# Attention in a perceiver block: exponentials kept in PSUM, conversions and a weight product placed elsewhere

**Profiler page.** The page is one execution under the profiler, slowest core; times in us unless marked ns, Lnnn a source line. Parts: engine busy times, 40 slices in busy tenths (PEclk is TensorE's granted clock), DMA queues, the critical chain, the costliest instruction groups (busy, mean ns, idle before and its releaser), DMA issues.

```text
span 95.9 us, 1786 instructions; the slowest of 8 cores (94.4 to 95.9 us)
## 1 busy us (share of the span) xinstructions
PE 86.6 (90%) x641; PEld 72.1 (75%) x641; DVE 63.8 (67%) x152; ACT 57.3 (60%) x137; POOL 37.5 (39%) x53
## 2 busy tenths in 40 slices
PE   4978699968999959999999999989989999999980
PEld 1327688947899959999979875554759878999960
DVE  1360295598987749889967625579799952781861
ACT  5200260856578599986999903349999912833720
POOL 3000389980532799992000340089850720000000
PEclk9999999999999999999999999999999999999999
DMA  1499999999999657710000000000000000000001
GB/s 43 59 333 265 320 289 301 364 356 322 238 346 338 159 47 194 280 62 7 0 0 0 0 0 0 0 0 0 0 7 0 3 0 0 0 7 0 0 0 55
DMA packets 4168, 10.54 MB, mean 110 GB/s; under 512 B 576, under 2 KB 1472, under 8 KB 3648
## 3 DMA queue, kind: packets, MB, share of 16 engines
q1 hardware_dynamic: 4160, 10.43, 36.2%
HBM read 10.30 MB, written 0.13 MB: 109 GB/s over the span
## 4 chain that ended last, share of the span: by engine, by line
PE 73%; DVE 12%; DMA 6%; issue 3%; ACT 3%; SPq 0%; DVEq 0%
PE ps L409 24%; PE ps L701 8%; DMA wq<-in_wq 6%; PE ps L401 6%; PE ps L626 5%; PE ps L402 5%; PE ps L494 4%; DVE qk_lo L985 4%; PE ps L608 4%; PE ps L536 4%; PE ps L727 3%; PE ps L642 3%; DVE terms L1109 2%; DVE probs L1001 2%; PE ps L478 2%
## 5 line engine op out<-in xcount | busy, mean ns | idle before, releaser
L761 ACT ACTIVATE probs<-ps,neg_max 128x257 f32<-128x257 f32 x16 | 7.7, 481 | 6.7 <-DVE neg_max L992 6.7
L1018 DVE SCALAR_TENSOR_TENSOR zT<-last_probs,rows,ps 128x256 f32<-128x256 f32 x16 | 7.0, 477 | 3.5 <-PE ps L409 3.5
L752 ACT CAST qk_hi<-ps 128x512 fp32r<-128x512 f32 x8 | 4.1, 603 | 6.9 <-PE ps L451 6.9
L409 PE MATMUL ps<-pT_hi,ctx_hi 128*128 128x256 f32 x32 | 6.7, 290 | 1.4 <-issue 1.4
L416 PE MATMUL ps<-idle 128*128 128x512 bf16 x19 | 6.8, 488 | 1.2 <-DVE idle L935 1.2
L626 PE MATMUL ps<-driven,tri_b 128*128 128x256 f32 x32 | 7.5, 381 | 0.5 <-DVE driven L1102 0.5
L701 PE MATMUL ps<-h,w 128*128 128x256 f32 x64 | 7.6, 278 | 0.0
L701 PEld LDWEIGHTS ps<-h,w 128*128 128x128 f32 x64 | 7.4, 188 | 0.1
L626 PEld LDWEIGHTS ps<-driven,tri_b 128*128 128x128 f32 x32 | 5.9, 190 | 2.0 <-issue 1.3
L409 PE MATMUL ps<-ctxT_hi,qk_hi 128*128 128x258 f32 x32 | 7.2, 306 | 0.2 <-DVE qk_lo L985 0.2
L1008 DVE TENSOR_TENSOR pT_lo<-ps,pT_hi 128x256 fp32r<-128x256 f32 x16 | 6.0, 416 | 1.6 <-ACT pT_hi L771 1.5
(11 more groups left out here) (163 smaller groups left out, 230.5 us busy)
## 6 DMA issues: line engine op xcount, KB each, us to landing
ctxT_raw<-in_ctxT SPq DMA_DIRECT2D x4, 258.0 KB, 10.2
wq<-in_wq SPq DMA_DIRECT2D x2, 512.0 KB, 7.7
wkT<-in_wk SPq DMA_DIRECT2D x2, 512.0 KB, 8.2
ctx_raw<-in_ctx SPq DMA_DIRECT2D x4, 256.0 KB, 11.2
wv<-in_wv SPq DMA_DIRECT2D x1, 1024.0 KB, 13.5
wo<-in_wo SPq DMA_DIRECT2D x1, 1024.0 KB, 16.6
k<-in_k SPq DMA_DIRECT2D x1, 1024.0 KB, 18.6
a_rows<-in_a_rows SPq DMA_DIRECT2D x1, 1024.0 KB, 10.7
```

Source lines behind the costliest of these rows:

```text
L409: last = pe.matmul(dst, lhs[i](k), rhs[j](k), start=(n == 0), stop=(n == 5))
L761: last = act.activation(probs[u % PB][:, gi, 0:SK], bank(2 * (u % 2) + gi, SK), ACT.Exp, bias=neg_max[:, u % PB, gi:gi + 1], accum_out=row ...
L1018: last = dve.scalar_tensor_tensor(zT[:, c, half * H // 2:(half + 1) * H // 2, b * L:(b + 1) * L], last_probs[u % 2][:].rearrange("p (h q) ...
```

**Starting point.**

| what | before |
|---|---|
| time, median of 3 runs (range) | 97.74 us (97.64 to 97.89) |
| the profiled execution's own time | 97.71 us |
| its span on the slowest core (all cores) | 95.9 us (94.4 to 95.9) |
| PE (TensorE matmul) busy | 86.6 us, 90% of the span |
| DVE (VectorE) busy | 63.8 us, 67% |
| ACT (ScalarE) busy | 57.3 us, 60% |
| POOL (GpSimd) busy | 37.5 us, 39% |
| chain of waits, by engine | PE 73%, DVE 12%, DMA 6%, issue 3%, ACT 3% |

**Reference program.**

```python
x = x + xattn(layernorm(x), ctx, ctx)     # q, k, v: 16 heads of 64; softmax over 257 keys; @ Wo + bo
x = x + scan(layernorm(x))                # delta = softplus((x @ W_x[:, :64]) @ W_dt + b_dt), 16 states
x = x + ffn(layernorm(x))                 # w = where(k, 1, -1) for k0 (512x1024), k1 (1024x1024), k2 (1024x256)
```

**Patch.** The exponentials overwrite the scores in PSUM. One VectorE operation for a unit then multiplies both banks by the inverse sums and writes the probabilities to SBUF, and the scores of the next unit but one wait for it. The rounding of the context's last blocks goes from ScalarE to GpSimd. Of k1's 8 blocks ScalarE converts 4 instead of 5, beginning at unit 4 instead of 3, and GpSimd the other 4. The projection's matmuls are issued in three parts: 2 before the last weighted context, 2 behind it, 4 behind the second values. Delta's weight product moves behind the projection, two fillers go, the matmul of b_out moves, and the copy of the turned x1 goes from ScalarE to VectorE.

```diff
             by_channel_low(2)
             context_high(ctx_raw, ctx_hi, 1, "ctx")
             by_key_low(1)
+            context_high(ctxT_raw, ctxT_hi, 3, "ctxT")
             by_channel_low(3)
-            by_key_low(2)
-            by_key_low(3)
+            for b in range(2, TB):
+                context_high(ctx_raw, ctx_hi, b, "ctx")
+                by_key_low(b)
             pool.wait_ge(sig["ident_ready"], 1)
             pool.wait_ge(sig["a_ready"], 1)
             pool.wait_ge(sig["ctx_lo"], TB)
...
             pool.wait_ge(sig["k1_in"], 16)
             pool.wait_ge(sig["qk_summed"], PAIRS)
             pool.wait_ge(sig["sign_ready"], 2)
-            for c in range(FC - 3, FC):
+            for c in range(FC // 2, FC):
                 second_weights(c)
             pool.wait_ge(sig["bo_in"], 16)
             pool.tensor_tensor(xb[:], x_in, bo[:], ALU.add).then_inc(sig["xb_ready"], 1)
...
                 if half == 0:
                     pe.wait_ge(sig["ctxT_lo"], b + 1)
                 if u >= 2:
-                    pe.wait_ge(sig["exp_done"], u - 1)
+                    pe.wait_ge(sig["probs_ready"], u - 1)
                 if u == 2:
                     pe.wait_ge(sig["last_ready"], 1)
                 for gi in range(2):
...
                     if pair % 2:
                         last.then_inc(sig["o_summed"], 1)
 
-            def project(half):
-                for c in range(4 * half, 4 * half + 4):
-                    if c % 4 == 0:
-                        pe.wait_ge(sig["oT_ready"], half + 1)
+            def project(first, end):
+                for c in range(first, end):
+                    if c == 0:
+                        pe.wait_ge(sig["oT_ready"], 1)
+                    if c == 4:
+                        pe.wait_ge(sig["oT_ready"], 2)
                     if c == 6:
-                        pe.wait_ge(sig["oT_ready"], half + 2)
+                        pe.wait_ge(sig["oT_ready"], 3)
                     last = pe.matmul(bank(2, D), oT[:, c, :], wo[:, c, :], start=(c == 0), stop=(c == PAIRS - 1))
-                if half:
+                if end == PAIRS:
                     last.then_inc(sig["attn_summed"], 1)
 
             queries(0)
...
             turn_probs(UNITS - 1)
             weighted_context(UNITS - 2)
 
+            pe.wait_ge(sig["wo_in"], 16)
+            project(0, 2)
+            weighted_context(UNITS - 1)
+            project(2, 4)
+            values(1)
+            project(4, PAIRS)
+
             pe.wait_ge(sig["wxd_c_ready"], 1)
             pe.wait_ge(sig["wdt_in"], 16)
             for c in range(DC):
                 last = pe.matmul(bank(3, D, c * D), wxd_c[:, c * P:(c + 1) * P], wdt[:], start=True, stop=True)
             last.then_inc(sig["wc_summed"], 1)
 
-            weighted_context(UNITS - 1)
-            pe.wait_ge(sig["wo_in"], 16)
-            project(0)
-            values(1)
-            project(1)
-
-            pe.wait_ge(sig["ones_set"], 1)
-            pe.wait_ge(sig["bout_in"], 16)
-            pe.matmul(bank(7, D), ones[:], bout[0:1, :], start=True, stop=False)
-            keep_awake(1, 1)
             pe.wait_ge(sig["x1_ready"], 1)
             for c in range(DC):
                 last = pe.transpose(bank(0, P, c * P), x1[:, c * P:(c + 1) * P], ident)
             last.then_inc(sig["x1_turned"], 1)
-            pe.matmul(bank(7, D), ident, x1[:], start=False, stop=False).then_inc(sig["skip_summed"], 1)
+            pe.matmul(bank(7, D), ident, x1[:], start=True, stop=False)
             pe.wait_ge(sig["wc_ready"], 1)
             pe.wait_ge(sig["x1T2_ready"], 1)
             two(bank(6, D), lambda k: x1T[:, k, :], lambda k: wc[:, k, :]).then_inc(sig["dt_summed"], 1)
...
                 last = pe.transpose(bank(0, P, c * P), xn2[:, c * P:(c + 1) * P], ident)
             last.then_inc(sig["xn2_turned"], 1)
             pe.matmul(bank(3, D), ident, xn2[:], start=True, stop=True).then_inc(sig["xn2_laid"], 1)
-            keep_awake(WARM[3], 1)
+            pe.wait_ge(sig["ones_set"], 1)
+            pe.wait_ge(sig["bout_in"], 16)
+            pe.matmul(bank(7, D), ones[:], bout[0:1, :], start=False, stop=False).then_inc(sig["skip_summed"], 1)
             pe.wait_ge(sig["wx_in"], 16)
             pe.wait_ge(sig["xn2T_ready"], 1)
             two(bank(5, 2 * NS), lambda k: xn2T[:, k, :], lambda k: wx_bc[:, k, :]).then_inc(sig["bc_summed"], 1)
...
             def exponentials(u, gi):
                 if gi == 0:
                     act.wait_ge(sig["max_ready"], u + 1)
-                    if u >= PB:
-                        act.wait_ge(sig["last_turned"], u - PB + 1)
-                last = act.activation(probs[u % PB][:, gi, 0:SK], bank(2 * (u % 2) + gi, SK), ACT.Exp,
+                last = act.activation(bank(2 * (u % 2) + gi, SK), bank(2 * (u % 2) + gi, SK), ACT.Exp,
                                       bias=neg_max[:, u % PB, gi:gi + 1], accum_out=row_sum[:, u % PB, gi:gi + 1])
                 if gi == 1:
                     last.then_inc(sig["exp_done"], 1)
...
             probs_high(0)
             exponentials(1, 0)
             exponentials(1, 1)
-            by_channel_high(3)
             for s in range(2, UNITS):
                 exponentials(s, 0)
                 probs_high(s - 1)
                 exponentials(s, 1)
                 last_probabilities(s - 1)
-                if 2 <= s < TB:
-                    by_key_high(s)
-                if s == 3:
+                if s == TB:
                     act.wait_ge(sig["k1_in"], 16)
                     act.wait_ge(sig["qk_summed"], PAIRS)
                     act.wait_ge(sig["sign_ready"], 2)
-                if s >= 3:
-                    second_weights(s - 3)
+                if s >= TB:
+                    second_weights(s - TB)
                 if s == 3:
                     act.wait_ge(sig["wxd_in"], 16)
                     act.activation(wxd_c[:], wxdT[:], ACT.Copy, scale=-1.0 / D, accum_out=wxd_mean[:]) \
...
                     .then_inc(sig["wout_c_ready"], 1)
             act.wait_ge(sig["bout_mean"], 1)
             act.activation(bout_c[:], bout[:], ACT.Identity, bias=bout_mean[:]).then_inc(sig["bout_c_ready"], 1)
+            act.wait_ge(sig["a_rows_in"], 16)
+            act.activation(a_rows[:], a_rows[:], ACT.Exp).then_inc(sig["a_rows_ready"], 1)
             act.wait_ge(sig["wc_summed"], 1)
             act.copy(wc[:].rearrange("p c n -> p (c n)"), bank(3)).then_inc(sig["wc_ready"], 1)
-            act.wait_ge(sig["a_rows_in"], 16)
-            act.activation(a_rows[:], a_rows[:], ACT.Exp).then_inc(sig["a_rows_ready"], 1)
-            act.wait_ge(sig["x1_turned"], 1)
-            act.copy(x1T[:].rearrange("p c n -> p (c n)"), bank(0, D)).then_inc(sig["x1T2_ready"], 1)
             act.wait_ge(sig["var2_ready"], 1)
             act.activation(lnv[:, 1:2], mv[:, 1, 1:2], ACT.Ln, bias=eps[:, 0:1]).then_inc(sig["ln2_ready"], 1)
             act.wait_ge(sig["ln2_ready"], 1)
...
                 dve.wait_ge(sig["exp_done"], u + 1)
                 dve.reciprocal(inv_sum[:, u % PB, :], row_sum[:, u % PB, :]).then_inc(sig["inv_ready"], 1)
                 dve.wait_ge(sig["inv_ready"], u + 1)
-                for gi in range(2):
-                    last = dve.tensor_scalar(probs[u % PB][:, gi, 0:SK], probs[u % PB][:, gi, 0:SK],
-                                             inv_sum[:, u % PB, gi:gi + 1], None, ALU.mult)
-                last.then_inc(sig["probs_ready"], 1)
+                if u >= PB:
+                    dve.wait_ge(sig["last_turned"], u - PB + 1)
+                dve.tensor_tensor(probs[u % PB][:, :, 0:SK], ps[:, 2 * (u % 2):2 * (u % 2) + 2, 0:SK],
+                                  spread(inv_sum[:, u % PB, :], 2, SK), ALU.mult).then_inc(sig["probs_ready"], 1)
 
             def probs_low(u):
                 for k in range(KC):
...
             dve.tensor_tensor(x1[:], bank(2, D), xb[:], ALU.add).then_inc(sig["x1_ready"], 1)
             dve.wait_ge(sig["x1_ready"], 1)
             statistics(1, x1[:])
+            dve.wait_ge(sig["x1_turned"], 1)
+            dve.tensor_copy(x1T[:].rearrange("p c n -> p (c n)"), bank(0, D)).then_inc(sig["x1T2_ready"], 1)
             dve.wait_ge(sig["rstd2_ready"], 1)
             dve.tensor_scalar(xn2[:], x1[:], mv[:, 1, 0:1], rstd[:, 1:2], ALU.subtract, ALU.mult) \
                 .then_inc(sig["xn2_ready"], 1)
```

More of the change, by code:

```diff
@@ L56 @@
 eps_set ones_set idle_set xb_ready a_ready a_rows_ready diag_ready wout_mean wout_c_ready bout_mean bout_c_ready diag_d_ready wc_summed wc_ready
-ctxT_hi_pool ctxT_hi_act ctxT_lo ctx_hi_pool ctx_hi_act ctx_lo
+ctxT_hi ctxT_lo ctx_hi ctx_lo
 stats1_ready var1_ready ln1_ready rstd1_ready xn1_ready x1T_turned x1T_ready q_summed bq_ready q_ready qk_summed qk_hi qk_lo
@@ L308, in _, with context_low @@
             pool.memset(ones[:], 1.0).then_inc(sig["ones_set"], 1)
[L310 to L315, removed]
+            def context_low(raw, hi, lo, b, name):
```

(11 more changed lines are left out.)

**Forecast.** TensorE was taken to set the pace through the attention and projection; gains of 0.9 + 1.0 + 0.7 = 2.6 us off 97.74 us, less a little for newly uncovered waits, gave 95.3 us, range 94.6 to 96.5.

**After the run.** New time over old: 0.9863, so faster.

| | before | changed |
|---|---|---|
| time, median of 6 runs each (range) | 97.81 us (97.19 to 98.35) | 96.41 us (96.14 to 96.70) |
| ratio to before (95% interval) | 1 | 0.9863 (0.9834 to 0.9892) |
| the profiled execution's own time | 97.71 us | 96.46 us |
| its span on the slowest core (all cores) | 95.9 us (94.4 to 95.9) | 94.4 us (92.5 to 94.4) |
| PE, DVE, ACT, POOL busy on that core | 86.6, 63.8, 57.3, 37.5 us | 86.5, 63.0, 54.7, 39.9 us |

A forecast was written before the change was run, and what follows sets the result against it.

The forecast's parts named there:

- First step: Start of the attention: one normalisation pass over both PSUM score banks takes about 0.67 us, not 1.64; about 0.9 us gained.
- the sum: The three gains on TensorE's chain added up: 0.9 + 1.0 + 0.7 = 2.6 us.
- Second step: TensorE's idle 1.02 us at 34.88: converting k1 a unit later, once it has landed, returns the whole 1.0 us.
- Third step: Around the last weighted context: delta's weight product goes into the wait for x1, the projection is split; net 0.7 us.
- the last key's sums: Behind the projection's first half of about 0.87 us: sums of 0.87 us and a hand-over; about 0.15 to 0.2 us shows.
- the way of x1: After the second values: the weight product's copy and x1's copy on VectorE finish some 0.1 us later than x1's copy before.
- waits behind the removed ones: On TensorE's chain: waits that come up once others are removed; a little taken off the 2.6 us for them.
- the scores' new wait for the probabilities: In the attention loop: costs nothing, as TensorE already waits for the normalised probabilities when it turns them.
- exponentials in PSUM don't stretch the loop: Steady loop; opposite case: PSUM collisions or 0.5 us more in each of six units, 98.1 us; slower given 0.04.

**Why the prediction was nearly right, and where it missed.**

The kernel took 96.41 us, inside the forecast range of 94.6 to 96.5 and faster as forecast, but at its upper end: 1.4 us were won, not 2.4. The main cause of what was won: TensorE no longer waits for VectorE's first normalisations nor for the load of k1. With either put back alone the gain shrinks: with the exponentials in SBUF the ratio to before was 0.992, where the changed kernel had 0.986 and, on another chip, 0.981, and TensorE needed 0.87 us more up to the first turned probabilities and 0.89 us more in the loop behind; with k1's conversion put back a unit earlier, TensorE idled 1.15 to 1.75 us on each of seven cores. These don't add up to the gain, since putting one back uncovers or lengthens waits that the others had set.

- First step, that one pass from PSUM takes about 0.67 us in place of 1.64 and the start gains 0.9 us: it took 0.69 us. On the slowest core the stage fell by 0.95 us, over eight cores by 0.65 us on average, since the old multiplications took 0.98 us on a core where GpSimd was at a rounding of 0.7 us, and 1.64 where it was at a subtraction of 1.3 us. The mechanism held; the size was that of the slowest core. The pass also ended a wait that the sum did not have, of 0.21 to 0.23 us for the seventh unit's probabilities on four cores. VectorE's multiplications from SBUF to SBUF are held up by GpSimd's operations beside them. The Trainium skill, "SBUF — State Buffer", section "SBUF: two separate sides", says that a shared pair of ports goes to GpSimd or to VectorE (there in a two-port mode, or with two inputs in SBUF) as an exclusive lock for a whole instruction; 0.62 us alone against up to 2.09 us beside GpSimd agrees.
- Second step, that moving k1's conversion a unit later returns 1.0 us: the stage of the loop fell by 1.51 us on the slowest core and by 0.87 us on average. The idle time near 34 us is gone; five cores had had 0.29 to 1.02 us of it, the slowest most, and three none. The mechanism held, and again the size was the slowest core's; what else the loop gained, 0.2 to 0.3 us on the three cores without that idle time, was not in the sum and wasn't traced.
- Third step, that delta's weight product and the split projection bring 0.7 us net: mis-sized, the term that failed. It measured 0.37 us in the traces of before and changed and 0.40 us with the old order put back. The forecast let "about 0.15 to 0.2 us" of the last key's sums show, and put the way of x1 "some 0.1 us later"; of the product's 1.06 us its own terms leave 0.76 to 0.81. In fact the product had filled VectorE's sums ahead of the last weighted context almost exactly, and two projection matmuls fill them no faster: the gain up to the second values was 0.69 us, so 0.37 us shows. And x1's way became 0.32 us longer. The forecast put the product into the wait for x1 at no cost, but there it takes 1.06 us where the matmul of b_out and a filler had taken 0.85, so that x1 is turned 0.21 us later; the 0.1 us forecast is the other part, 0.11 us from there on.
- Missing from the sum: a wait that comes up because TensorE is earlier. The forecast took less than 0.2 us off for waits behind the removed ones and named none. A block of instructions (TensorE's, by inference from its stops) landed too late on some cores, while the 1 MB load of a_rows was under way, and TensorE stopped for 1.16 us on the core that ended last, 0.89 us on another, in the middle of the first values. Before, TensorE came there 1.2 us later on average, 2.6 us on the slowest core, and the block had landed by 40.4 us on every core; no core stopped. The load itself was issued 6.6 us earlier than before on the slowest core (26.3 us in place of 32.9), since GpSimd now does all the rounding of the context and no longer waits for ScalarE's. With a_rows held back until the first values were done no core stopped, and the time on the same chip was 95.56 us against 96.13, a ratio to before of 0.974 (0.970 to 0.979) against 0.981 (0.977 to 0.985).
- That the scores' new wait for the probabilities costs nothing, and that exponentials in PSUM don't stretch the loop: both held; the loop's stage is the same on all cores within 0.05 us, TensorE has no idle stretch of over 0.15 us in it, and an exponential takes 457 ns in place of 481.

So the shortfall against the sum of 2.6 us has two parts. The stop is the largest that a run isolates: 0.57 us on the chip where both kernels ran. There the changed kernel had won 1.9 us. The other part is the size of the terms: read as averages over the cores, the three gave 1.9 us, 0.3 us of the difference in the third. With a_rows held back the gain was 2.6% on one chip and 2.1% (1.6 to 2.6) on the other, and the sum stood for 2.7%. That the time still fell into the range owes something to its width: its upper end is 0.1 us away.

What stays open is how much of the stop is owed to TensorE being early and how much to the load being issued early. With k1's conversion put back, or with the exponentials in SBUF, the load was issued early too and no core stopped, so the first is needed; the second alone wasn't tried, and the load landed at 39.4 to 43.8 us before and at 40.9 to 45.1 after, not much later. Open are also how often a core stops in executions that weren't profiled, and why the changed kernel's ratio was 0.986 in one comparison and 0.981 in another, with intervals that overlap.

The Trainium skill, "Runtime: NRT & Kernel Launch", section "Instruction fetch mechanics", says that a sequencer fetches its instructions in blocks of 16 KiB through a DMA queue of its own while it executes the block before, and that this is mostly hidden. The size and the queue agree with the five blocks of 16,384 bytes in the trace. Hidden it was on most cores; on six of 24 it was not, for up to 1.2 us (two profiles of the changed kernel and one with the old order behind the attention, in all of which TensorE came early and a_rows wasn't held back).

**What to carry to other kernels.**

When one engine's chain is shortened, look for what was on time only because that engine was late: loads in the background and its own instruction blocks, which such a load can hold up. Here the block landed at up to 44.0 us beside a load of 1 MB, and by 39.7 us with the load held back; a large load that isn't urgent is better held until a known point of the program. An idle stretch inside a loop without waits is read from the instruction blocks' landing times, not from semaphores. A page of the slowest core shows the core with the largest waits (here 1.0 us for k1, which three of the eight cores didn't have); a look at all cores tells how much of each wait is there to be won.

**What the runs showed of the hardware that was not expected.**

- TensorE can stop for want of instructions: six stops of 0.3 to 1.2 us, all before the same matmul, each ending 1.4 to 1.6 us after a block of 16,384 bytes landed, and none where that block landed 0.6 us or more before the first values began.
- Two VectorE multiplications from SBUF to SBUF took 0.62 us alone, 0.97 to 1.77 us beside GpSimd's context work in the kernel before, up to 1.92 us beside its later work there, and up to 2.09 us with all of the context's rounding on GpSimd; from PSUM the same work took 0.69 to 0.70 us whatever GpSimd did.
